# A cross-attention and 4-bit feed-forward kernel: order of the feed-forward units, place of the scales, and who issues their transfers

**Trace summary.** The page is one execution under the profiler, slowest core; times in us unless marked ns, Lnnn a source line. Parts: engine busy times, 40 slices in busy tenths (PEclk is TensorE's granted clock), DMA queues, the critical chain, the costliest instruction groups (busy, mean ns, idle before and its releaser), DMA issues.

```text
span 132.5 us, 2038 instructions; the slowest of 8 cores (131.8 to 132.5 us)
## 1 busy us (share of the span) xinstructions
PE 120.0 (91%) x778; PEld 64.5 (49%) x778; DVE 102.7 (77%) x118; ACT 76.9 (58%) x85; POOL 8.9 (7%) x39
## 2 busy tenths in 40 slices
PE   0758699995899999999999999999999999999990
PEld 0756477784694444444444445445444554544430
DVE  0677784289999999989999997777877999833452
ACT  4175988927999976729877309270934653521200
POOL 1730200006500000000000000000000000000000
PEclk9999999999999999999999999999999999999999
DMA  4899999997599899998879999857557655554122
GB/s 145 184 265 310 335 295 342 355 329 286 157 286 189 282 364 195 240 417 203 236 304 247 237 241 266 263 174 216 164 205 210 228 167 168 143 107 95 40 77 82
DMA packets 7104, 29.98 MB, mean 226 GB/s; under 512 B 824, under 2 KB 1336, under 8 KB 5304
## 3 DMA queue, kind: packets, MB, share of 16 engines
q1 hardware_dynamic: 7096, 29.86, 76.5%
HBM read 22.52 MB, written 0.52 MB: 174 GB/s over the span
## 4 chain that ended last, share of the span: by engine, by line
PE 81%; DMA 7%; ACT 4%; DVE 3%; SPq 2%; issue 1%; DVEq 0%
PE ps L818 66%; DMA wdq<-in_ctx 7%; PE ps L734 5%; PE ps L748 4%; PE ps L782 3%; PE ps L844 3%; ACT late L465 1%; DVE x L693 1%; ACT wdq L380 1%; DVE stats L516 1%; ACT xT L471 1%; ACT s_bc L410 1%; ACT nibs L396 1%; ACT aT L448 0%; DVE raw L725 0%
## 5 line engine op out<-in xcount | busy, mean ns | idle before, releaser
L623 DVE TENSOR_TENSOR wdq<-nibs,s_bc 128x4096 f16<-128x4096 int16 (+3 forms) x48 | 74.5, 1595 | 12.9 <-DMA s_bc<-s_late 12.9
L818 PE MATMUL ps<-wdq,xT 128*128 128x512 f16 (+1 forms) x288 | 60.2, 363 | 0.3 <-ACT xT L471 0.2
L396 ACT ACTIVATE nibs<-raw 128x2048 int32<-128x2048 int32 (+3 forms) x20 | 31.8, 1595 | 26.7 <-DMA raw<-in_packed 22.2
L818 PEld LDWEIGHTS ps<-wdq,xT 128*128 128x128 f16 x288 | 26.9, 96 | 30.7 <-issue 0.5
L818 PE MATMUL ps<-wdq,hT 128*128 128x512 f16 x132 | 30.7, 386 | 0.0
L818 PEld LDWEIGHTS ps<-wdq,hT 128*128 128x128 f16 x132 | 12.4, 96 | 15.8
L748 PE MATMUL ps<-ones 128*128 128x128 f16 x186 | 13.3, 234 | 4.2 <-DMA x<-in_x 4.2
L748 PEld LDWEIGHTS ps<-ones 128*128 128x128 f16 x186 | 12.5, 106 | 5.6 <-issue 4.2
L410 ACT CAST s_bc<-ps 128x1024 bf16<-128x1024 f32 (+3 forms) x14 | 11.4, 867 | 2.5 <-PE ps L782 2.5
L432 ACT COPY hT<-ps 128x1024 f16<-128x1024 f16 (+2 forms) x12 | 8.5, 741 | 7.5 <-PE ps L844 7.5
L380 ACT ACTIVATE wdq<-wdq,x,cst 128x1024 int32<-128x1024 f32 (+1 forms) x9 | 10.0, 1139 | 3.2 <-DMA wdq<-in_ctx 3.2
(11 more groups left out here) (81 smaller groups left out, 51.0 us busy)
## 6 DMA issues: line engine op xcount, KB each, us to landing
raw<-in_packed SPq DMA_DIRECT2D x14, 1024.0 KB, 17.2
s_bc<-s_late SPq DMA_DIRECT2D x13, 512.0 KB
wdq<-in_ctx SPq DMA_DIRECT2D x7, 512.0 KB, 12.0
raw<-in_packed SPq DMA_DIRECT2D x2, 512.0 KB, 18.8
raw<-in_packed SPq DMA_DIRECT2D x2, 384.0 KB, 15.2
x<-in_x SPq DMA_DIRECT2D x1, 514.0 KB, 3.3
late<-in_scales SPq DMA_DIRECT2D x1, 512.0 KB, 6.6
wdq<-in_ctx SPq DMA_DIRECT2D x2, 256.0 KB, 14.4
```

Source lines behind the costliest of these rows:

```text
L396: nc.scalar.activation(nibs[:, u % NIB_SLOTS, 0:flat(u)], raw[:, u % RAW_SLOTS, 0:flat(u)], ACT.Copy, scale=float(2 ** LOW_SHIFT)).then_in ...
L623: nc.vector.tensor_tensor(dst, src, by.to_broadcast([P, k1 - k0, NIBS * n]), ALU.mult).then_inc(weighed, 1)
L818: ins = nc.tensor.matmul(ps[:, acc_bank(u), 0:n], turned[:, row, tile + kk, :], w, start=begin, stop=end)
```

**Timings so far.**

| what | before |
|---|---|
| time, median of 2 runs | 134.73 us (134.41 to 135.05) |
| the profiled execution's own time | 134.27 us |
| its span, slowest of 8 cores | 132.5 us (all cores 131.8 to 132.5) |
| granted TensorE clock, by core | 0.996 to 1.000 |
| TensorE (PE) busy | 120.0 us, 91% |
| VectorE (DVE) busy | 102.7 us, 77% |
| ScalarE (ACT) busy | 76.9 us, 58% |
| DMA | 29.98 MB, 226 GB/s on average |
| DVE idle, ended by the landing of sent scales | 12.9 us |
| ACT idle before the shifts, ended by the landing of packed weights | 22.2 us |

**Task.**

```python
q1 = fake_quant(layernorm(x), x1_scale, x1_zp)      # clip(round(v / s + z), 0, 255), then (q - z) * s
q2 = fake_quant(ctx, x2_scale, x2_zp)
x = x + q1 @ q2                                     # x 2x512x1024, ctx 2x1024x1024
y = layernorm(x)
W1, W3, W2 = (dequant_q40(w, s) for w, s in ...)    # each int32 holds two signed 4-bit values, one scale for 64 values
a, b = y @ W1.T, y @ W3.T                           # hidden 2752
x = x + (silu(a) * b) @ W2.T
```

**Patch.** It does five things. The first chunk of hidden columns becomes the second, so that units 0 and 1 have 512 columns and units 2 and 3 have 192. The eight scale rows of a unit stand 4 partitions apart in place of 16. The second half of the normalised row is written by VectorE, the first still by ScalarE. ScalarE issues the broadcast DMAs of the scales, SyncE only the loads. The spreads and their copies, the shift of unit 1, the scaling of `s_late` and the dummy matmuls in the front are put in other places: before the normalisation the scales of unit 0 alone are spread and copied, and of 14 dummy matmuls after each of products 2 to 6, 7 are left ahead of each of products 4 to 6. The layouts of the host follow (left out here, as are the renamed indices).

```diff
@@ -34,6 +34,8 @@
 CHUNKS = [HID % BANK] + [BANK] * (HID // BANK)
 CHUNK_AT = [sum(CHUNKS[:c]) for c in range(len(CHUNKS))]
 NC_ = len(CHUNKS)
+
+UP_ORDER = [1, 0] + list(range(2, NC_))
 UP_CHI = 4
 UP_CLO = GROUP // UP_CHI
@@ -45,7 +47,7 @@
 UP_UNITS = 2 * NC_
-UNITS = [(UP_CHI, CHUNKS[u // 2]) for u in range(UP_UNITS)] + [(BLOCKS[b][3], BANK) for b, _ in DOWN]
+UNITS = [(UP_CHI, CHUNKS[UP_ORDER[u // 2]]) for u in range(UP_UNITS)] + [(BLOCKS[b][3], BANK) for b, _ in DOWN]
 PAIRS = [KC] * UP_UNITS + [BLOCKS[b][1] for b, _ in DOWN]
 NU = len(UNITS)
 UNIT_AT = [sum(k * n for k, n in UNITS[:u]) for u in range(NU)]
@@ -53,14 +55,16 @@
+
 LANE = 16
+STEP = 4
 LANES = P // LANE
 ROW = NIBS * BANK
 EARLY = 4
 QUARTER = ROW // 4
-EARLY_LANES = [(0, 2), (1, 3), (4, 6, 8, 10), (5, 7, 9, 11)]
+EARLY_LANES = [(0, 2, 4, 6), (1, 3, 5, 7), (8, 10), (9, 11)]
 S_TILES = 2
-LATE_S, EARLY_S = range(S_TILES)
+EARLY_S, LATE_S = range(S_TILES)
 MATRICES = 3
 PICKS = 12
@@ -84,15 +88,13 @@
 FINE = 4
-SPREADS = [(0, 0, 6, 1), (1, 0, 7, 1), (0, 1, 2, 1), (1, 1, 3, 1), (2, 0, 6, 2), (2, 1, 2, 2), (3, 0, 6, 2), (3, 1, 4, 2),
+SPREADS = [(0, 0, 6, 2), (0, 1, 2, 2), (1, 0, 6, 2), (1, 1, 2, 2), (2, 0, 6, 1), (3, 0, 7, 1), (2, 1, 4, 1), (3, 1, 5, 1),
            (5, 0, 6, 2), (5, 1, 4, 2), (7, 0, 6, 2), (7, 1, 4, 2), (9, 0, 6, 2), (9, 1, 4, 2)]
 SPREAD_NO = {(v, piece): e for e, (v, piece, _, _) in enumerate(SPREADS)}
 SPREAD_UNITS = sorted({v for v, *_ in SPREADS})
 SENT_UNITS = [v for v in range(NU) if v not in SPREAD_UNITS]
-
-EARLY_SPREADS = 6
-
-HOSTED = {v - 3: v for v in SPREAD_UNITS if v >= EARLY - 1}
+AFTER_PART = {(1, 0): [4, 5], (1, 1): [6, 7]} | {(v - 3, piece): [SPREAD_NO[v, piece]] for v in SPREAD_UNITS if v >= EARLY
+                                                 for piece in range(PIECES)}
 MASK_AT = P
 IDENT_COLS = MASK_AT + MATRICES * S_TILES * NIBS
@@ -115,6 +117,11 @@
     _, _, b0, n = SPREADS[e]
     return max([i + 1 for i, (_, _, c0, m) in enumerate(SPREADS[:e]) if c0 < b0 + n and b0 < c0 + m], default=0)
+
+
+def lane_rows(i):
+    first = STEP * LANES * (i // STEP)
+    return slice(first + i % STEP, first + STEP * LANES, STEP)
 def sent_to(v):
@@ -165,8 +172,8 @@
         h_rows = late[:, 0:h_cols].bitcast(F16).rearrange("p (i t c) -> p i t c", i=PIECES, t=2)
         h_full = late[:, h_cols:h_cols + 2 * BANK].rearrange("p (s n) -> p s n", s=2)
         silu_a = late[:, h_cols + 2 * BANK:h_cols + 4 * BANK].rearrange("p (s n) -> p s n", s=2)
-        s_raw = [late[:, 0:ROW], late[:, ROW:ROW + QUARTER]]
-        s_parts = [s_late, s_early]
+        s_raw = [late[:, ROW:ROW + QUARTER], late[:, 0:ROW]]
+        s_parts = [s_early, s_late]
         xn = late[:, ROW + QUARTER:ROW + QUARTER + D]
         ctx_land = wdq[:, 2:4, :, :, :].rearrange("p s i n j -> p (s i n j)").bitcast(F32) \
...
@@ -288,16 +307,6 @@
                     sp.wait_ge(nib_ok, u - RAW_SLOTS + 1)
                 words = packed[P * UNIT_AT[u]:P * (UNIT_AT[u] + flat(u))].rearrange("(p n) -> p n", p=P)
                 sp.dma_start(raw[:, u % RAW_SLOTS, 0:flat(u)], words).then_inc(raw_in[u % RAW_SLOTS], 16)
-
-            def send_scales(v):
-                if v == SENT_UNITS[0]:
-
-                    sp.wait_ge(s_lo_ok[LATE_S], NIBS)
-                sp.wait_ge(weighed, weighed_to(v - S_SLOTS, 1))
-                i = v - EARLY
-                rows = s_late[i:P:LANE, :, :].rearrange("k i n -> k (i n)").rearrange("k (o n) -> k o n", o=1)
-                sp.dma_start(s_bc[:, v % S_SLOTS, :, :], rows.to_broadcast([LANES, LANE, PIECES * ROW])).then_inc(
-                    sent_in[v % S_SLOTS], 16)
             sp.dma_start(x2[:, :], x).then_inc(x_in, 16)
             sp.dma_start(ident[:, :], ident_in).then_inc(ident_in_s, 16)
@@ -310,10 +319,6 @@
                 load(u)
                 if u == RAW_SLOTS:
                     sp.dma_start(ident16[:, :], ident16_in).then_inc(ident16_in_s, 16)
-                if u - 1 in SENT_UNITS:
-                    send_scales(u - 1)
-            if NU - 1 in SENT_UNITS:
-                send_scales(NU - 1)
             for i, (par, c0, c1) in enumerate(OUT_PARTS):
                 sp.wait_ge(out_ok, i + 1)
...
@@ -396,11 +401,20 @@
                 nc.scalar.activation(nibs[:, u % NIB_SLOTS, 0:flat(u)], raw[:, u % RAW_SLOTS, 0:flat(u)], ACT.Copy,
                                      scale=float(2 ** LOW_SHIFT)).then_inc(nib_ok, 1)
-            def hold_scales(v, piece):
-
+            def send_scales(v):
+
+                if v == SENT_UNITS[0]:
+
+                    act.wait_ge(s_lo_ok[LATE_S], NIBS)
+                    act.wait_ge(weighed, weighed_to(v - S_SLOTS, 1))
+                rows = s_late[lane_rows(v - EARLY), :, :].rearrange("k i n -> k (i n)").rearrange("k (o n) -> k o n", o=1)
+                nc.scalar.dma_start(s_bc[:, v % S_SLOTS, :, :], rows.to_broadcast([LANES, LANE, PIECES * ROW])).then_inc(
+                    sent_in[v % S_SLOTS], 16)
+
+            def hold_scales(e):
+
+                v, piece, b0, banks = SPREADS[e]
                 n = NIBS * UNITS[v][1]
-                e = SPREAD_NO[v, piece]
-                _, _, b0, banks = SPREADS[e]
                 act.wait_ge(spread_ok, e + 1)
                 if v >= S_SLOTS:
...
@@ -453,32 +467,30 @@
             scales_hi(EARLY_S)
             for i in range(3, len(CTX_PARTS)):
                 scale_ctx(i)
+            hold_scales(0)
+            hold_scales(1)
             shift(0)
-            for e in range(4):
-                hold_scales(*SPREADS[e][0:2])
-            act.wait_ge(scales_in[LATE_S], 16)
-            scales_hi(LATE_S)
             act.wait_ge(about_ok, 1)
-            for j in range(2):
-
-                half = slice(4 * j, 4 * j + 4)
-                nc.scalar.activation(xn.rearrange("p (t j c) -> p t j c", t=KC, j=KC)[:, half],
-                                     x2[:, 0:D].rearrange("p (j t c) -> p t j c", j=KC, t=KC)[:, half], ACT.Identity,
-                                     scale=l(ABOUT), bias=l(CENTRE)).then_inc(xn_ok, 1)
-            shift(1)
+            nc.scalar.activation(xn_half(0), x_half(0), ACT.Identity, scale=l(ABOUT), bias=l(CENTRE)).then_inc(xn_ok[0], 1)
             for j in range(2):
                 act.wait_ge(x_turned, j + 1)
                 nc.scalar.copy(xT[:, 0, 4 * j:4 * j + 4, :].rearrange("p k t -> p (k t)"), ps[:, 4 + j, :]).then_inc(xT_hi, 1)
-            hold_scales(2, 0)
+            hold_scales(2)
+            shift(1)
+            hold_scales(3)
+            act.wait_ge(scales_in[LATE_S], 16)
+            scales_hi(LATE_S)
             shift(2)
-            hold_scales(2, 1)
             turned = 0
             for u in range(NU):
-                if u in HOSTED and HOSTED[u] < EARLY:
-                    for piece in range(PIECES):
-                        hold_scales(HOSTED[u], piece)
+                if u == 1:
+                    for part in range(PIECES):
+                        for e in AFTER_PART[u, part]:
+                            hold_scales(e)
                 if u + NIB_SLOTS < NU:
                     shift(u + NIB_SLOTS)
+                if u + NIB_SLOTS + 1 in SENT_UNITS:
+                    send_scales(u + NIB_SLOTS + 1)
                 for r in TURNS.get(u - 1, []):
                     hold_turned(turned)
                     turned += 1
@@ -486,13 +498,15 @@
                     silu(u // 2)
                 if u % 2 == 1 and 3 <= u < UP_UNITS + 3:
                     hidden_hi((u - 3) // 2)
-                if u in HOSTED and HOSTED[u] >= EARLY:
-                    for piece in range(PIECES):
-                        hold_scales(HOSTED[u], piece)
+                if u > 1:
+                    for part in range(PIECES):
+                        for e in AFTER_PART.get((u, part), []):
+                            hold_scales(e)
                 if u == 5:
                     act.wait_ge(rbias_ok, 1)
-                    act.wait_ge(xn_ok, 2)
+                    for j in range(2):
+                        act.wait_ge(xn_ok[j], 1)
                     nc.scalar.activation(x2[:, 0:D], x2[:, 0:D], ACT.Identity, bias=c(RBIAS)).then_inc(x_plus, 1)
         @block.vector
...
@@ -699,9 +713,10 @@
             link(nc.vector.tensor_scalar(l(ABOUT).bitcast(I32), l(VAR).bitcast(I32), -0.5, ABOUT_BITS, ALU.mult, ALU.add))
             nc.vector.tensor_scalar(l(CENTRE), l(MEAN), l(ABOUT), -1.0, ALU.mult, ALU.mult).then_inc(about_ok, 1)
+            dve.wait_ge(about_ok, 1)
+            nc.vector.tensor_scalar(xn_half(1), x_half(1), l(ABOUT), l(CENTRE), ALU.mult, ALU.add).then_inc(xn_ok[1], 1)
             nc.vector.scalar_tensor_tensor(l(VAR), l(VAR), l(ABOUT), l(ABOUT), ALU.mult, ALU.mult).then_inc(var_ok, 1)
             weigh_piece(0, 0)
-            scales_lo(LATE_S)
             for j in range(2):
                 dve.wait_ge(xT_hi, j + 1)
                 nc.vector.tensor_tensor(xT[:, 1, 4 * j:4 * j + 4, :].rearrange("p k t -> p (k t)"), ps[:, 4 + j, :],
```

(92 more changed lines are left out.)

**Forecast.** The prediction took TensorE, never short of work once the units begin, as the bound. Units starting 3.1 to 3.7 us earlier, partly given back at unit 4, left a gain of 2.0 to 3.0 us: 132.6 us, range 130.5 to 134.5.

**After the run.** The changed kernel is slower by 6.6%.

A forecast was written before the change was run, and what follows sets the result against it.

The forecast's parts named there:

- TensorE is never short of work, so the columns of a unit can be reordered for nothing: From the units' first matmul on: 40 matmuls take 9.00 us without a gap, so only an earlier start can win.
- An earlier start by 3.1 to 3.7 us: In the front: products end 2.3 us earlier, normalised row's writes fall from 1.52 to about 0.8, a 0.73 us shift goes.
- The copies side by side and the shift out of their way: Before the units: two writes of the normalised row take about 0.8 us, not 1.52; the 0.73 us shift before xT's copies goes.
- VectorE ends the first piece of unit 4 at 48 to 49: At unit 4: VectorE, its lead lost, finishes weighing then, so TensorE gains 2.0 to 3.0 us there, not 3.7.
- ScalarE's own queue should cut the wait for scales: At unit 5's successor: sending from ScalarE's queue shortens a 0.67 us wait for scales that isn't on the path.
- The other side, a landing at 50 to 52 us and a time of 136 us: At unit 4: DMA full of weight loads delays sent scales, TensorE waits, about 136 us; no chance of its own given.

**Why the prediction was wrong.**

The forecast was 132.6 us, within 130.5 to 134.5; the kernel took 144.59 us, ratio 1.066 (1.062 to 1.071). The main cause is that the broadcast transfers of the scales went from SyncE's queue to ScalarE's. In the kernel before they stood in one queue with the weight loads, and SyncE issued no further load until it had issued a send. On ScalarE's queue they share the DMA engines with all the loads that SyncE now issues as fast as buffers come free. The first of them took 14.7 us to land on the slowest core (10.3 to 14.8 us by core) in place of at most 9.3; with the sends put back on SyncE alone it took 7.4 us and the kernel 138.79 us; and with that one part done alone in the kernel before, the time rose from 135.04 to 141.3 us (two executions). Of the 14.7 us, 5.3 passed before a first packet of the scales moved, while 1.31 MB of loads moved from 40 to 45 us. With the sends moved alone in the kernel before, and with the late scales early in the changed kernel, it was 5.9 and 5.5 us, and 1.2 us with no load in flight. So the delay has two parts of about 4 us: the longer wait for the first packet (5.3 in place of 1.2 us) and the longer transfer behind it (9.4 in place of 5.3 us), while both queues moved packets. That the loads make both is shown; how they hold up the first packet is not.

The steps of the prediction, one by one:

- **TensorE is never short of work, so the columns of a unit can be reordered for nothing.** The rate was right: 40 matmuls took 9.00 us in both kernels. It held only as long as VectorE kept up, and TensorE stood 10.3 us before unit 4.
- **An earlier start by 3.1 to 3.7 us.** The first matmul of the units came at 30.86 in place of 33.48, so 2.6 us, of one core each. The products ended at 25.70 in place of 27.10, because the last context tile was clipped at 24.95 on this core (24.18 before), and no longer because of dummy matmuls: 1.4 us, not 2.3. The residual and the statistics behind them took 0.6 us less. The copies side by side and the shift out of their way brought 0.6 us, not up to 1.4: the stretch from the writes to the first matmul went from 2.87 to 2.29 us.
- **VectorE ends the first piece of unit 4 at 48 to 49.** It ended at 58.07, after a wait of 9.34 us for the scales. Its own work would have allowed the forecast: it was done with unit 3 at 46.4, and the piece takes 2.3 us. The sum left out that TensorE also needs the hidden product of the first chunk, which VectorE makes right behind the piece and which takes 0.74 us with 512 columns in place of 0.41 with 192. Without the wait for the scales, unit 4 would have started near 49.4 on this core (an estimate from these rows), a gain of 1.5 us, not 2 to 3. In the 46.4 are 1.69 us of waiting for ScalarE's copies of the scales of units 2 and 3, which came late because ScalarE stood at its first send until the late scales were ready, a cost of the move that the sum did not have; with the sends back on SyncE unit 3 was done at 44.2.
- **"ScalarE's own queue should cut the wait for scales": this step failed.** It took a queue of its own for a way around the loads, and let unit 4's scales land in time for VectorE to start on them by 46.7 us: issued at 40.94, they landed at 55.65. The trace of before shows how long such a transfer can take: unit 6's scales were issued by SyncE at 42.03 and VectorE waited for them until 56.68, 14.6 us. A send was slow in one queue too, but there its wait held the following loads back. When later loads were held back in the changed kernel and the sends left on ScalarE, unit 4's transfer landed in 6.5 us, although the kernel, at 141.44 us, then lost the time at unit 8's scales.
- **The other side, a landing at 50 to 52 us and a time of 136 us.** The mechanism was named and its size was wrong. By core, VectorE started on unit 4 between 50.2 and 55.8 us; the core at 50.2 had a span of 136.4 us and the one at 55.8 of 143.0. The sum left out that TensorE's clock halves behind such a stop, which is 2.7 us on the slowest core, and that the slowest of eight cores sets the time.

The other parts of the change had little weight in the loss. Scale rows 4 partitions apart: none that shows, 144.68 us with 16 put back. The late scaling of the late scales: 1.9 us between the medians with ScalarE's queue (142.70 us when put back) and 1.2 us, on two chips, with SyncE's (138.79 to 137.55); in both pairs the intervals of the ratios overlap, so neither is sure. With the sends on SyncE and the late scales early again the kernel was still 1.8% slower than before (0.9 to 2.7%), although three of its cores ended in 129.5 us or less, against 131.8 us for the best core of before. On those cores the front and the order of the units give what was forecast: on core 0 the 40 matmuls behind unit 4's second spread start at 52.39 us, in the kernel before at 55.44, 3.05 us later. One core of that execution, where VectorE waits 3.30 us for unit 4's scales, TensorE stands 2.85 us behind it and the clock falls, takes it away. Why those scales are late on some cores stays open.

How the DMA engines share is told in the Trainium skill, "DMA: Bandwidth & Descriptors", section "Queues, rings and completion order": each engine goes round between the queues it has work for, a packet at a time, and a queue of its own gives no engines of its own. This case's trace agrees for 45 to 55 us, where both queues moved data, 149 packets of the scales beside 256 of the loads. The 5.3 us between the issue and the first packet of the scales do not follow from that alone.

That a broadcast alone keeps only half of the DMA engines busy (share 0.51 to 0.55 with the loads held back) is what the same page, section "Why a DMA increments its semaphore by 16 and not by 1", makes of a transfer whose source has 8 as its outermost dimension, and its destination 128: it is split over 8 engines. The trace here shows the share and 115 to 160 GB/s; which engines were used, no view of it shows. It fits the distance of the rows being worth nothing, since that leaves the outermost dimension at 8.

**What to carry to other kernels.**

A transfer in a second queue does not overtake the first queue's traffic: it shares the DMA engines with it, and whoever issued loads between the sends before will now issue them ahead. Before moving an urgent small transfer to another queue, read from the trace how long it is in flight and how many loads will be outstanding beside it, and keep the loads from running ahead, in one queue or by a wait. Price a stop of TensorE of 2.85 us or more at more than its length, as the clock fell behind each one of that length read here, and on eight cores price the worst core, not the typical one.

**What the hardware showed that was not expected.**

- A 512 KB broadcast from 8 rows of SBUF takes 6.5 us from issue to use with no loads in flight, at half of the DMA engines' share, and 14.7 to 17.0 us on the slowest cores beside weight loads on another queue. Its first packet moves 1.2 us after the issue in the one case and 5.0 to 5.9 us after it in the other.
- An idle stretch of 2.85 us (the changed kernel with the sends on SyncE and the late scales early) was followed by the half clock, 8 matmuls in 3.59 us, and the 10.3 us of the changed kernel cost no more of it: 3.59 us for the same 8, and 2.7 us in all. With the loads held back, a stop of 1.85 us was followed by 8 matmuls in 1.98 us, at the full clock.
- The same program and the same weights let VectorE start on unit 4 between 50.2 and 55.8 us on the eight cores of one execution, and spans of 136.4 to 143.0 us.
